# Weighing v for all 512 queries of a step at once, with late score banks and a rebuilt feed-forward section

**Profiler page.** How to read it: one execution, slowest core, us unless ns; L and a number is a source line. 1 busy time by engine, 2 the same in 40 slices (tenths; PEclk the granted TensorE clock), 3 DMA queues, 4 the chain that set the end, 5 groups by cost and what they waited for, 6 DMA issues and landing times.

```text
span 807.1 us, 17113 instructions
## 1 busy us (share of the span) xinstructions
PE 764.7 (95%) x6692; PEld 313.8 (39%) x6692; DVE 707.4 (88%) x956; ACT 640.6 (79%) x1185; POOL 262.7 (33%) x335
## 2 busy tenths in 40 slices
PE   4369999999999999999999999999999999999995
PEld 3123333333333333333333333333333333457874
DVE  6798889999999889999998899999999999356762
ACT  2506888888888888888888888888888889776773
POOL 6601554744444568444301310000000000134673
PEclk9557999999999999999999999999999999999998
DMA  6861011163231112564200003432100000001111
GB/s 162 177 107 55 16 48 43 50 199 76 43 76 43 50 27 85 169 135 98 48 21 17 23 17 102 107 51 45 36 17 24 17 11 26 31 33 38 41 37 43
DMA packets 34515, 49.32 MB, mean 61 GB/s; under 512 B 12931, under 2 KB 22404, under 8 KB 33414
## 3 DMA queue, kind: packets, MB, share of 16 engines
q1 hardware_dynamic: 30050, 37.06, 19.7%
q0 software_dynamic: 2592, 9.44, 3.9%
q10 hardware_dynamic: 1796, 1.76, 0.8%
HBM read 32.25 MB, written 15.99 MB: 60 GB/s over the span
## 4 chain that ended last, share of the span: by engine, by line
DVE 53%; PE 40%; issue 2%; POOL 2%; DMA 1%; ACT 1%; ACTq 0%; POOLq 0%; DVEq 0%
DVE mx L858 52%; PE ps L1098 12%; PE ps L1066 10%; PE ps L1076 6%; PE ps L1223 3%; PE ps L1217 3%; PE ps L1119 2%; PE ps L1160 1%; PE ps L1022 1%; DMA q_parts<-qkp 1%; PE ps L1027 1%; PE ps L1018 1%; PE ps L1147 1%; POOL rs L613 1%; PE ps L1167 0%
## 5 line engine op out<-in xcount | busy, mean ns | idle before, releaser
L858 DVE TENSOR_REDUCE mx<-ps 128x2 f32<-128x1024 f32 x512 | 620.6, 1222 | 36.4 <-PE ps L1066 35.9
L731 ACT ACTIVATE pr<-ps 128x512 f32<-128x512 f32 x1024 | 553.4, 597 | 95.5 <-PE ps L1076 39.7
L1066 PE MATMUL ps<-kx,qx 62*128 62x512 f32 x1024 | 379.8, 465 | 22.0 <-DMA qx<-q_parts 11.2
L1076 PE MATMUL ps<-qx,kx 64*128 64x512 f32 x1024 | 376.2, 452 | 0.0
L1098 PE MATMUL ps<-pr,vst 128*18 128x256 f32 (+1 forms) x3968 | 318.2, 393 | 0.0
L1066 PEld LDWEIGHTS ps<-kx,qx 62*128 62x128 f32 x1024 | 153.8, 191 | 247.1 <-DVE mx L858 213.8
L1076 PEld LDWEIGHTS ps<-qx,kx 64*128 64x128 f32 x1024 | 151.4, 186 | 13.7 <-ACT pr L731 6.8
L1098 PEld LDWEIGHTS ps<-pr,vst 128*18 128x18 f32 x3968 | 66.7, 96 | 177.2 <-issue 101.5
L571 POOL CAST mparts<-mt 128x32 fp32r<-128x32 f32 x32 | 6.7, 209 | 388.7 <-DVE mt L873 388.7
L1223 PE MATMUL ps<-wdn,wst 128*128 128x128 f32 x256 | 32.6, 278 | 0.8 <-ACT wst L749 0.8
L1223 PEld LDWEIGHTS ps<-wdn,wst 128*128 128x128 f32 x256 | 30.1, 192 | 2.4 <-ACT wst L749 2.0
(11 more groups left out here) (103 smaller groups left out, 391.2 us busy)
## 6 DMA issues: line engine op xcount, KB each, us to landing
kx<-k_parts SPq DMA_DIRECT2D x64, 128.0 KB, 4.4
qx<-q_parts SPq DMA_DIRECT2D x124, 64.0 KB, 2.9
q_parts<-qkp SPq DMA_DIRECT2D x21, 256.0 KB, 5.5
wst<-L_ffn_up_weights POOLq DMA_DIRECT2D x9, 512.0 KB, 4.2
wst<-L_ffn_down_weights POOLq DMA_DIRECT2D x9, 512.0 KB, 4.3
k_parts<-qkp SPq DMA_DIRECT2D x8, 512.0 KB, 4.6
o_sums<-osb SPq DMA_DIRECT2D x64, 36.0 KB
qkp<-o_sums SPq DMA_DIRECT2D x16, 144.0 KB
```

Of the source, the lines that this page charges most:

```text
L731: nc.scalar.activation(pr[:, 2 * (s % 3) + n // 2, n % 2, :], ps[:, SCORE_BANKS[scores.place("s", s, n)], :], ACT.Exp).then_inc(exp_done, 1)
L858: nc.vector.tensor_reduce(mx[:, c // STEPS % 2, :, c % STEPS, k], ps[:, MAX_BANKS[maxima.place("max", c, k)], :], AX.X, ALU.max).then_inc( ...
L1066: nc.tensor.matmul(banks[:, side, :], side_rows(qx, SROWS, side)[:, g, j, t * P:(t + 1) * P], side_rows(kx, SROWS, side)[:, g, j, k * 512: ...
L1076: nc.tensor.matmul(ps[:, SCORE_BANKS[scores.place("s", s, n)], :], side_rows(kx, ROWS, side)[:, g, j, kt * P:(kt + 1) * P], side_rows(qx, ...
```

**Old kernel.**

| what | value |
|---|---|
| time, median of three runs | 808.2 us |
| the profiled execution: its time, its span | 809.0 us, 807.1 us |
| busy: TensorE, VectorE, ScalarE, GpSimd | 764.7, 707.4, 640.6, 262.7 us |
| steps with maxima, 86 to 684 us (598 us): TensorE, VectorE, ScalarE busy | 596.8, 570.3, 523.0 us |
| from the last maximum to the end, 684 to 808 us (124 us): the same | 113.0, 68.1, 82.6 us |
| of that, 773 to 808 us (35 us): the same | 24.1, 15.1, 19.2 us |
| VectorE idle before its reductions, put down to TensorE, 100 to 680 us | 26.1 us in 33 waits, the longest 1.6 |
| chain that ended last, shares | VectorE 53%, TensorE 40% |

**Task.**

```python
def attn(x, W_qkv, b_qkv, W_out, b_out):
    q, k, v = split(x @ W_qkv + b_qkv, 3)             # each reshaped to (B, N, 16, 8)
    energy = einsum('bqhe,bkhe->bqhk', q, k)
    a = softmax(energy, axis=-1) / sqrt(128)
    return einsum('bihv,bvhd->bihd', a, v).reshape(B, N, 128) @ W_out + b_out

def ffn(x, ...):
    h = x @ W_exp + b_exp
    h = gelu(butterfly(h, up_weights) + up_bias)      # 9 butterfly stages of width 512
    h = butterfly(h, down_weights)
    return h @ W_con + b_con + down_bias

x = x + layernorm(attn(layernorm(x), ...))
x = x + layernorm(ffn(layernorm(x), ...))
```

**Patch.**

- Weighing v: one call a step, for the step before, right after the fourth score of a step. It covers all 512 queries in four matmuls instead of eight of 256 (two sets of four). Where only the first head group of a pair is being summed and the step isn't the first of the pair, the matmul has 9 output rows a head instead of 18.
- Score ring: from step 244 (of 256) on, two more banks (1 and 6), which the maxima have left, join the three.
- Front part: the sums are no longer transposed on TensorE. The denominators are loaded from DRAM as 128 x 64, inverted by VectorE, stored, and loaded again repeated eight times a head; GpSimd multiplies them with the sums, loaded with channels on partitions, which gives the input of the W_out matmul directly. Four blocks are ahead instead of three; blocks 0 to 6 are prepared during units 21 to 31.
- Feed-forward turns: hidden layer in four full banks, one block ahead of the contraction; contraction in two halves with a bank each; two or four buffers for every intermediate; normalisation statistics separate for each of the three norms; the last block is finished and stored in two halves.

The core of the diff (declarations of tiles and semaphores, the calls that follow from them, and the unchanged arithmetic of the norms are left out):

```diff
@@ -40,15 +40,27 @@
 EPS = 1e-5
 LEAD = 13
 SCORE_BANKS = (2, 3, 4)
+LATE_BANKS = (1, 6)
 MAX_BANKS = (slice(0, 2), slice(6, 8))
 TB = 512
 BT = TB // P
 BLOCKS = B * N // TB
+AHEAD = 4
+RCP = H * TB // P
+HID_BANKS = (2, 3, 4, 6)
+OUT_BANKS = (5, 1)
...
+def share_at(u):
+
+    den = u - 21 if 21 <= u < 27 else 6 if u == 28 else None
+    num = u - 22 if 22 <= u < 28 else 6 if u == 29 else None
+    return den, num
...
     for s in range(TOTAL):
+        if s == TOTAL - LEAD + 1:
+            for bank in LATE_BANKS:
+                scores.more(bank, "max", 2 * TOTAL)
         for n in range(HG):
...
+
+            def load_shares(t):
+                sp.wait_ge(rcp_ready, t + 1)
+                sp.dma_start(r_dram[t].rearrange("h (c t) -> (h c) t", t=RCP), rcp[:, t % 2, :]
+                             ).then_inc(rcp_stored, 16)
+                if t >= 1:
+                    sp.wait_ge(att_ready, t)
+                sp.dma_start(num[:, :], o_dram[t // 2, t % 2, :, 0:D, :]).then_inc(share_loaded, 16)
+                sp.wait_ge(rcp_stored, 16 * (t + 1))
+                sp.dma_start(share[:, :], r_dram[t].unsqueeze(1).to_broadcast([H, D, TB])
+                             ).then_inc(share_loaded, 16)
...
+            def make_att(t):
+                if t == 0:
+                    pool.wait_ge(k_stored, KST * B)
+                    for h in range(2):
+                        pool.wait_ge(q_stored[h], QST * B)
+                pool.wait_ge(share_loaded, 32 * (t + 1))
+                nc.gpsimd.tensor_tensor(att_t[:, t, :], num[:, :], share[:, :], ALU.mult).then_inc(att_ready, 1)
...
+            def gelu(t):
+                if t >= 2:
+                    act.wait_ge(y2_mm, 2 * (t - 1))
+                for c in range(HC):
+                    act.wait_ge(h_mm, HC * t + c + 1)
+                    nc.scalar.activation(gt[t % 2][:, c, :], ps[:, HID_BANKS[c], :], ACT.Gelu,
+                                         bias=bup[:, c:c + 1]).then_inc(gelu_done, 1)
...
-            turn_act(0, True, True, True, False)
-            with act.Fori(1, BLOCKS - 3) as k:
-                turn_act(k, True, True, True, True)
-            for k in range(BLOCKS - 3, BLOCKS):
-                turn_act(k, False, k + 1 < BLOCKS, k < BLOCKS, True)
-
+            gelu(0)
+            for k in range(BLOCKS):
+                if k + 1 < BLOCKS:
+                    gelu(k + 1)
+                if k + 2 < BLOCKS:
+                    copy_x1(k + 2)
+                if k >= 1:
+                    norm_o(k - 1)
+                if AHEAD <= k + 3 < BLOCKS:
+                    norm_x(k + 3)
 
...
+            def invert(t):
+                dve.wait_ge(den_loaded, 16 * (t + 1))
+                if t >= 2:
+                    dve.wait_ge(rcp_stored, 16 * (t - 1))
+                nc.vector.reciprocal(rcp[:, t % 2, :], den[:, t % 2, :]).then_inc(rcp_ready, 1)
...
+                dve.wait_ge(rs_o, t + half + 1)
+                for tt in range(half * BT // 2, (half + 1) * BT // 2):
+                    last = nc.vector.tensor_scalar(y2[:, t % 2, tt, :], y2[:, t % 2, tt, :], mv3[:, t % 2, 2, tt, 0:1],
+                                                   rs3[:, t % 2, 2, tt:tt + 1], ALU.subtract, ALU.mult)
+                last.then_inc(last_normed, 1)
+                dve.wait_ge(last_normed, half + 1)
+                x1 = x_all[:, t * BT:(t + 1) * BT, :][:, tts, :]
+                nc.vector.tensor_tensor(x1, x1, y2[:, t % 2, tts, :], ALU.add).then_inc(last_ready, 1)
+
+            read_y(0)
...
+            norm_y(2)
+            norm_y(3)
+            stats_x(2)
+            stats_x(3)
+            norm_x(2)
+            norm_x(3)
+            for k in range(BLOCKS):
+                if k >= 1:
+                    read_y2(k - 1, 1)
+                    aggregate_o(k - 1)
+                if k == 1:
+                    invert(BLOCKS - 1)
+                if k + AHEAD < BLOCKS:
+                    read_y(k + AHEAD)
+                read_y2(k, 0)
+                if k + AHEAD < BLOCKS:
+                    norm_y(k + AHEAD)
+                    stats_x(k + AHEAD)
+            aggregate_last(0)
+            read_y2(BLOCKS - 1, 1)
+            aggregate_last(1)
+            for half in range(2):
+                finish_last(half)
 
...
-            def weigh_v(s, part):
+            def weigh_v(s):
 
 
 
                 u, kt = s // STEPS, s % STEPS
                 b, g = u // (2 * NG), u % NG
                 begins = kt == 0 and u % 2 == 0
-                if s < 0 or (begins and part == 0):
+                if s < 0:
                     return
-                t = slice(0, QH) if begins else slice(part * QH // 2, (part + 1) * QH // 2)
-                if part == 0 or begins:
-                    pe.wait_ge(exp_done, HG * (s + 1))
+                width = 2 * VW if begins or u % 2 == 1 else VW
+                pe.wait_ge(exp_done, HG * (s + 1))
                 if begins:
                     pe.wait_ge(o_bank_free, u // 2 + 1)
                     if s % BATCH == 0 and s > 0:
                         pe.wait_ge(piece_split, splits_before(piece_of("v", b, 1) + 1))
                 for h in range(HG):
-                    last = nc.tensor.matmul(ps[32 * h:32 * h + 2 * VW, 5, t], vst[:, b % 2, kt, g, h, :],
-                                            pr[:, 2 * (s % 3) + h // 2, h % 2, t],
-                                            start=begins, stop=(kt == STEPS - 1 and u % 2 == 1 and part == 1))
-                if part == 1:
-                    last.then_inc(pv_done, 1)
+                    last = nc.tensor.matmul(ps[32 * h:32 * h + width, 5, :], vst[:, b % 2, kt, g, h, 0:width],
+                                            pr[:, 2 * (s % 3) + h // 2, h % 2, :],
+                                            start=begins, stop=(kt == STEPS - 1 and u % 2 == 1))
+                last.then_inc(pv_done, 1)
...
+            def project_out(t):
+                pe.wait_ge(att_ready, t + 1)
+                if t == 0:
                     pe.wait_ge(ffn_w_ready, 2)
                 else:
                     pe.wait_ge(y_read, t)
...
-
                 if n == 0:
                     feedforward_weights()
-                elif 1 <= n <= 9 and n % 3 == 1:
-                    t = n // 3
-                    untranspose(t, t % 2, t // 2, first=t == 0)
-                elif 1 <= n <= 9 and n % 3 == 2:
-                    transpose_att(n // 3)
-                elif 1 <= n < 9:
-                    project_out(n // 3 - 1)
+                elif n in (1, 2, 4, 9):
+                    project_out((1, 2, 4, 9).index(n))
+                elif n in (7, 8):
+                    transpose_x1(n - 7)
...
-                    transpose_x1(0)
-                beside_attention(s - (TOTAL - 11))
-            weigh_v(TOTAL - 2, 1)
-            weigh_v(TOTAL - 1, 0)
-            weigh_v(TOTAL - 1, 1)
+                beside_attention(s - (TOTAL - 12))
+            weigh_v(TOTAL - 1)
 
...
-                if first:
+            def hidden(t):
+                pe.wait_ge(x1t_ready, t + 1)
+                for c, bank in enumerate(HID_BANKS):
+                    if t >= 1:
+                        pe.wait_ge(gelu_done, HC * (t - 1) + c + 1)
+                    nc.tensor.matmul(ps[:, bank, :], up_y[:, 0, c * P:(c + 1) * P], x1t[t % AHEAD],
+                                     start=True, stop=True).then_inc(h_mm, 1)
...
+            def contract(t, half):
+                pe.wait_ge(gelu_done, HC * (t + 1))
+                if t >= 1:
+                    pe.wait_ge(y2_read, 2 * (t - 1) + half + 1)
+                elif half == 0:
                     pe.wait_ge(o_bank_free, UNITS // 2 + 1)
-                if i == 0:
...
-            def turn_pe_ffn(k, front, slot, use, first=False, last=False):
-                hidden(k, 0)
-                hidden(k, 1)
-                if front:
-                    untranspose(k + 3, slot, use)
-                hidden(k, 2)
-                hidden(k, 3, first)
-                hidden(k, 4)
-                if front:
-                    transpose_att(k + 3)
-                pe.wait_ge(gelu_done, k * len(PIECES) + len(PIECES) - 1)
-                if not first:
-                    pe.wait_ge(y2_read, k)
+                for tt in range(half * BT // 2, (half + 1) * BT // 2):
+                    for c in range(HC):
+                        last = nc.tensor.matmul(ps[:, OUT_BANKS[half], tt % 2 * P:(tt % 2 + 1) * P],
+                                                gt[t % 2][:, c, tt * P:(tt + 1) * P], wdn[:, c, :],
+                                                start=(c == 0), stop=(c == HC - 1))
+                last.then_inc(y2_mm, 1)
+
+            hidden(0)
+            for k in range(BLOCKS):
+                if k + 1 < BLOCKS:
+                    hidden(k + 1)
+                if k + AHEAD < BLOCKS:
+                    project_out(k + AHEAD)
                 contract(k, 0)
+                if k + 2 < BLOCKS:
```

(214 more changed lines are left out.)

314 lines of the change are left out of this document (134 added, 180 removed).

**Effect.** Slower: a run takes 2.9% more time than it did.

The changed kernel takes 831.8 us (median of four runs, 831.48 to 832.47), against 808.4 us before (the median of four runs): a ratio of 1.029, 95% interval 1.0275 to 1.031. It is 23 us slower. The forecast was 792 us, so its direction was wrong.

The account below looks back on a forecast made before the run. VectorE's reductions were taken to pace the steps with maxima (change 0, give or take 8 us), TensorE the rest after 684 us. There 2 + 10.5 + 4 + 1 - 1, about 16.5 us gained, gave 792 us, range 781 to 806.

Parts of the forecast that it names:

- VectorE paces the steps with maxima, TensorE close behind: Steps with maxima: two VectorE reductions of 1222 ns make 2.44 us; VectorE idles only 36.4 us on TensorE in 256 steps.
- TensorE gets 0.14 us a step back: Steps with maxima: weighing in one set of 0.98 us, not two of 0.56; only part of 36.4 us stalls can return.
- The burst counts for nothing, give or take 8 us: Stretch up to the last maximum: the change in time was counted as 0, give or take 8 us.
- The slow case: Steps with maxima: maxima ready late behind the burst stall VectorE 0.1 us, 243 steps lose 24 us; 816 us; slower 0.09.
- The end gains 16.5 us: After the last maximum, where TensorE leads: 2 + 10.5 + 4 + 1 - 1, about 16.5 us gained.
- the transposes: After the last maximum: transposes of sums and attention output leave TensorE, 5.5 and 5.0 us, all on its path.
- the double buffers: Last three feed-forward turns: double buffers hide about 4 us of TensorE's waits while GpSimd and ScalarE scale and normalise.
- the finish in halves: End of the kernel: finishing the last block in halves should give 1 us.
- The 2 us for wider weighing: Last 13 steps, after the last maximum: weighing all 512 queries in one set gives 13 times 0.14, about 2 us.

**Why the prediction was wrong.**

**The main cause of the slower time.** Weighing v for all 512 queries of a step in one burst of 0.98 us, instead of two sets of 0.56 us for 256 queries each, lengthened a step with maxima from 2.45 to 2.63 us where nothing else disturbs it, and from 2.56 to 2.72 us on average. Up to the last maximum that is a loss of 37.3 us. TensorE runs its matmuls in program order, and the four scores of a step go to ScalarE through a ring of three PSUM banks. Score 4 of a step must wait until ScalarE's exponential has read score 1 out of its bank; the burst stands behind score 4, and score 1 of the next step behind the burst. The trace shows four pieces end to end: from score 1 to its exponential 0.57 us, to score 4 0.65, to the burst 0.43, to the next score 1 0.98, in sum 2.63 us. With the two sets of 256 queries put back in the changed kernel and all else kept, it took 792.7 us instead of 831.8; with the burst alone put into the kernel before, 857.7 instead of 807.9, and 38 us of that loss came up to the last maximum. The same loop with a set of 0.56 us in place of 0.98 is 2.21 us (worked out), less than the 2.44 of VectorE's two reductions, and so it was never seen before the change.

The Trainium skill, page TensorE: Matmul & The Clock Gate (Part 2), states that only weight loads are pulled ahead and that matmuls stay in program order. The trace agrees: with VectorE's reductions cut to half of each row, 0.69 us, VectorE sat idle 1.34 us before a reduction while maxima waited behind the burst. The Trainium skill, page Perfetto Trace Analysis, section Matmuls, advises rotating independent groups through different PSUM banks so that their reading overlaps the next group. The kernel did rotate, through three banks. In these runs three were enough with a set of 0.56 us between score 4 and the next score 1, and too few with one of 0.98.

Point by point:

- *VectorE paces the steps with maxima, TensorE close behind.* Right for the kernel before, and for the changed kernel with the two sets of 256 queries put back, where the last maxima end at 686.2 us against 688.4.
- *TensorE gets 0.14 us a step back.* Its work did fall, from two sets of 0.56 to one of 0.98 us. But TensorE's total was not what mattered once its order tied it to ScalarE.
- *The burst counts for nothing, give or take 8 us.* This is the step that failed; it was 37 us of loss. The prediction weighed TensorE's work in a step against VectorE's 2.44 us, and the burst against the two pairs of maxima, and never followed the ring of three score banks.
- *The slow case: maxima come just too late for VectorE, 0.1 us a step, 816 us.* The side was right and the mechanism wrong. With exponentials over half of the queries in the changed kernel, which leave TensorE's and VectorE's work alone, the step was 2.43 us; with reductions over half of each row, 0.69 us instead of 1.22, it stayed at 2.62. The stall that VectorE shows (82.4 us before its reductions against 36.4) is a consequence. The size, 0.18 us a step, is set by the sum of the loop less VectorE's 2.45.
- *The end gains 16.5 us.* Measured: 14.4 us, from the last maximum to the end (118.7 to 104.3 us). The last 13 steps gave 4.1 of it and the turns of the feed-forward section 10.3. The transposes that left the last 13 steps had taken 2.2 and 2.0 us there. No run took the transposes, the double buffers (4 us, for which the prediction has no sum) and the finish in halves apart, so only their total is confirmed. The 2 us for wider weighing were oversized: with the two sets of 256 queries put back, the last 13 steps took 34.4 us against 33.7. In three of these steps ScalarE worked without a gap, twelve exponentials in 5.99 us, 2.00 us a step, so less work on TensorE could not shorten them.

```profile
741.64 5.99 ACT L796 ACTIVATE pr<-ps 128x512 f32<-128x512 f32 x12 [0.69 <-PE ps L1154]
...
743.76 1.05 PE L1175 MATMUL ps<-pr,vst 128*18 128x512 f32 x8
...
745.72 1.05 PE L1175 MATMUL ps<-pr,vst 128*18 128x512 f32 x8
```

These lines are of the changed kernel's timeline. The same burst with five banks makes a step of 1.96 us; with three banks and no maxima, in the kernel before with only the burst added, it made one of 2.59. That fits the loop being opened and closed by the number of banks, although the two kernels differ in more than that in this stretch.

The first stretch lost 37.3 and the rest gave 14.4, which is the 22.9 us by which the two profiled spans differ (830.0 and 807.1).

**What to carry to other kernels.**

Beside each engine's sum in a step, add up each loop through a ring of buffers: with n places, the producer's item waits for the consumer of the item n back, and everything that stands in the producer's queue between counts in full. Merging two short pieces of work into one long piece can save time on the engine and still lengthen the step, if the long piece stands in such a loop; here 0.14 us of TensorE's time saved a step cost 0.18 us of the step. Two cheap tests tell such a loop from a late input: shorten the consumer in the loop and the step falls; shorten the engine that shows the idle time and it stays.

**What the runs showed of the hardware.**

- Matmuls of 9 or 18 output rows that write different groups of 32 partitions took as long in fours as in twos: two heads over 512 queries held TensorE for 0.96 us and four heads for 0.98, so splitting a set of four by heads doubled its cost and took the kernel to 996.4 us. The Trainium skill's page TensorEngine Tiling (Array Packing) says, under Key Properties, that different tiles of the array can execute matmuls in parallel; these two numbers agree with it.
- Nine output rows a head or eighteen make no difference that can be seen: the sets of either width start 0.97 to 0.98 us ahead of the next matmul.
- With the burst alone in the kernel before, the granted clock was 1.00 at 730 to 735 us, 0.69 at 735 to 740 and 0.50 (1.2 of 2.4 GHz) at 740 to 750. Ahead of the fall TensorE was busy 4.55 of 5 us, with a gap of 0.45 us in each step; a set of 0.98 us took 1.8 to 1.9 us at the low clock. In the kernel before, TensorE was busy throughout this stretch of its own (10.00 of 10 us) and the clock stayed at 1.00. This run lost 10.7 us behind the last maximum (129.4 against 118.7 us), all of it in the last 13 steps. Three steps at the low clock took 15.5 us and the next three, with the same matmuls at full clock, 10.1, so an estimated 5.4 us of the loss are the clock. Why it fell here and not in the kernel before is not shown.
